# One product of a selective scan moved to GpSimd, and the scan's input moved to PSUM

## The edit

State times C is issued on GpSimd instead of VectorE, in place in `ring` as before. u*B goes to PSUM banks 2 and 3, one place instead of three; the scan reads it there and writes `ring`. So u*B waits for the scan of the state before, and the scan now waits for the `ring` buffer to be free. The sum over states of both groups uses banks 0 and 1, and later users of banks 2 and 3 wait for the group's last scan. VectorE's order alternates u*B and scan; GpSimd's order gets 32 products, two or more of them ahead of its small work for A's norms.

```diff
@@ Rings.take @@
         if kind == "sum_s":
 
             self.sums[g] = bank
+            self.at[ring] += GB
+            self.tenant[BXB:BXB + GB] = [("bx", g, 0)] * GB
             unit = ("y", g, 0)
@@ ORDER @@
-        "A.conv B.conv A.norm A.scale A.x1 B.norm B.x1 B.scale A.z*3 B.z A.dtend B.z*2 A.bx*2 A.rec A.bx A.hc "
-        "A.rec*2 A.hc A.bx A.hc A.rec A.hc A.bx A.rec A.bx A.hc A.rec A.bx A.hc A.rec A.bx A.hc A.rec A.bx A.hc "
...
+        "A.conv B.conv A.norm A.scale A.x1 B.norm B.x1 B.scale A.z*3 B.z A.dtend B.z*2 A.bx A.rec A.bx A.rec A.bx "
...
+        "A.bx A.rec A.bx A.rec A.bx A.rec A.bx A.rec B.dtend B.bx A.y B.rec B.bx A.wout*3 B.rec B.bx A.norm "
+        "A.scale B.rec B.bx B.rec B.bx B.rec B.bx A.gu B.rec B.bx A.gu*2 B.rec B.bx A.gu A.dn B.rec B.bx A.dn*2 "
...
     POOL_: in_order(
-        "A.norm B.norm A.setup*2 A.norm*2 B.norm*2 A.x5 A.norm B.x5 B.norm")}
+        "A.norm B.norm A.setup*2 A.hc*16 B.hc*2 A.norm B.hc*7 A.norm B.hc*7 B.norm*2 A.x5 A.norm B.x5 B.norm")}
@@ views @@
+        def bx_in_psum():
+
+            return P[:, BXB:BXB + 2, :].rearrange("p k n -> p (k n)")[:, 0:NPAD]
@@ tensor: bank_of @@
+                    elif kind == "bx":
+                        pe.wait_ge(s_h.sem, s_h.at(g))
@@ vector @@
-                    if j >= NRING:
-                        dve.wait_ge(s_add.sem, j - NRING + 1)
-                    T.tensor_tensor(padded(ring[:, j % NRING, :]), toks(zu[g][:, :, :]), b_or_c(j, 0), ALU.mult
-                                    ).then_inc(s_bx.sem, 1)
+                    if j:
+                        dve.wait_ge(s_h.sem, j)
+                    T.tensor_tensor(padded(bx_in_psum()),
+                                    toks(zu[g][:, :, :]), b_or_c(j, 0), ALU.mult).then_inc(s_bx.sem, 1)
                 elif kind == "rec":
 
                     j = S * g + k
                     dve.wait_ge(s_bx.sem, j + 1)
                     dve.wait_ge(s_ab.sem, MD * (j + 1))
-                    v = ring[:, j % NRING, :]
-                    T.tensor_tensor_scan(v, abar[:, j % NABAR, :], v, 0.0, ALU.mult, ALU.add).then_inc(s_h.sem, 1)
-                elif kind == "hc":
-                    j = S * g + k
-                    dve.wait_ge(s_h.sem, j + 1)
-                    v = padded(ring[:, j % NRING, :])
-                    T.tensor_tensor(v, v, b_or_c(j, 1), ALU.mult).then_inc(s_hc.sem, 1)
+                    if j >= NRING:
+                        dve.wait_ge(s_add.sem, j - NRING + 1)
+                    T.tensor_tensor_scan(ring[:, j % NRING, :], abar[:, j % NABAR, :], bx_in_psum(), 0.0, ALU.mult, ALU.add
+                                         ).then_inc(s_h.sem, 1)
@@ gpsimd @@
+                elif kind == "hc":
+
+                    j = S * g + k
+                    pool.wait_ge(s_h.sem, j + 1)
+                    v = padded(ring[:, j % NRING, :])
+                    Q.tensor_tensor(v, v, b_or_c(j, 1), ALU.mult).then_inc(s_hc.sem, 1)
```

More of the change, by code:

```diff
@@ L52 @@
 NABAR, NRING, NBC, NGE = 3, 3, 4, 2
+BXB = 2
 SPC = 30.0
@@ L163 @@
     DVE_: in_order(
-        "A.conv B.conv A.norm A.scale A.x1 B.norm B.x1 B.scale A.z*3 B.z A.dtend B.z*2 A.bx*2 A.rec A.bx A.hc "
-        "A.rec*2 A.hc A.bx A.hc A.rec A.hc A.bx A.rec A.bx A.hc A.rec A.bx A.hc A.rec A.bx A.hc A.rec A.bx A.hc "
-        "A.rec A.bx A.hc A.rec A.bx A.hc A.rec A.bx A.hc A.rec A.bx A.hc A.rec A.bx A.hc A.rec A.bx A.hc A.rec "
-        "A.bx A.hc A.rec B.dtend A.hc B.bx*2 A.y B.bx B.rec A.wout B.hc A.wout*2 B.rec A.norm B.bx B.hc A.scale "
-        "B.rec B.hc B.bx B.rec B.hc B.bx B.rec A.gu B.hc B.rec A.gu B.bx B.hc A.gu B.rec A.gu B.bx B.hc B.bx A.dn "
@@ L169 @@
[L169 to L173, removed]
@@ L174 @@
-        "B.gl*3 A.eo B.b2*3 B.w2 B.gl*4 B.eo B.w1 B.eo B.gl*2 B.eo B.gl*3 B.w1 B.eo B.gl B.eo B.gl*2 B.eo B.w2 "
-        "B.gl*5 B.eo B.gl B.w2 B.eo*5"),
+        "A.conv B.conv A.norm A.scale A.x1 B.norm B.x1 B.scale A.z*3 B.z A.dtend B.z*2 A.bx A.rec A.bx A.rec A.bx "
+        "A.rec A.bx A.rec A.bx A.rec A.bx A.rec A.bx A.rec A.bx A.rec A.bx A.rec A.bx A.rec A.bx A.rec A.bx A.rec "
+        "A.bx A.rec A.bx A.rec A.bx A.rec A.bx A.rec B.dtend B.bx A.y B.rec B.bx A.wout*3 B.rec B.bx A.norm "
@@ new lines @@
+        "A.scale B.rec B.bx B.rec B.bx B.rec B.bx A.gu B.rec B.bx A.gu*2 B.rec B.bx A.gu A.dn B.rec B.bx A.dn*2 "
+        "B.rec B.bx A.norm A.x3 A.scale B.rec B.bx B.rec B.bx A.qp*3 B.rec B.bx B.rec B.bx B.rec B.bx A.S B.rec "
+        "B.bx A.S*7 B.rec A.pl B.y A.w1 A.pl B.wout A.w1 B.wout*2 B.norm B.scale A.sum B.gu*4 B.dn A.sum B.dn*2 "
+        "B.norm A.ow*3 B.scale B.x3 B.qp*3 B.S*4 A.m2 B.S*2 A.m2 B.S*2 A.m2 A.norm B.pl A.scale A.xs A.gate A.top "
+        "A.cbt A.b2*3 B.sum B.pl A.w1 A.eo*3 A.w1 B.sum A.eo*2 B.ow*3 A.eo B.m2*3 B.norm A.eo B.scale A.eo*2 B.xs "
@@ L176 @@
+        "A.eo B.gate B.w2 A.eo B.top B.gl*3 B.cbt B.gl*3 A.eo B.b2*3 B.w2 B.gl*4 B.eo B.w1 B.eo B.gl*2 B.eo "
+        "B.gl*3 B.w1 B.eo B.gl B.eo B.gl*2 B.eo B.w2 B.gl*5 B.eo B.gl B.w2 B.eo*5"),
     POOL_: in_order(
-        "A.norm B.norm A.setup*2 A.norm*2 B.norm*2 A.x5 A.norm B.x5 B.norm")}
+        "A.norm B.norm A.setup*2 A.hc*16 B.hc*2 A.norm B.hc*7 A.norm B.hc*7 B.norm*2 A.x5 A.norm B.x5 B.norm")}
 PLACES = place_banks()
@@ L210, in pieces @@
         done += step
-MEMSETS = 15
+MEMSETS = 16
 TOKEN_LOADS = sum(len(list(pieces(L * b, NP))) + len(list(pieces(L * b + NP, NTXT))) for b in range(GB))
@@ L403, in padded, with b_or_c @@
             return slot.rearrange("p (m b l) -> p m b l", m=MD, b=GB)[:, :, :, 1:LP]
+        def bx_in_psum():
+            return P[:, BXB:BXB + 2, :].rearrange("p k n -> p (k n)")[:, 0:NPAD]
+        def b_or_c(j, part):
+            row = bc[:, j % NBC, part * N:part * N + N]
+            return tok(row).unsqueeze(1).to_broadcast([128, MD, GB, L])
         def expert(x):
@@ L916, in plus_psum @@
                                 ).then_inc(evac.sem, 1)
-            def b_or_c(j, part):
-                row = bc[:, j % NBC, part * N:part * N + N]
-                return tok(row).unsqueeze(1).to_broadcast([128, MD, GB, L])
             def per_token(v):
@@ L966, in _ @@
                 T.memset(v, 1.0).then_inc(s_memset.sem, 1)
+            zeros += [bx_in_psum().rearrange("p (a l) -> p a l", l=LP)[:, :, 0:1]]
             for v in zeros:
```

## What the kernel has to compute

```python
dt = jax.nn.softplus(jnp.einsum('blr,dr->bld', dt_in, W_dt) + b_dt)
A = -jnp.exp(A_log)
A_bar = jnp.exp(dt[..., None] * A)
Bx = (dt * z)[..., None] * Bm[:, :, None, :]
def comb(e1, e2):
    a1, b1 = e1
    a2, b2 = e2
    return (a1 * a2, a2 * b1 + b2)
_, h = jax.lax.associative_scan(comb, (A_bar, Bx), axis=1)
y = jnp.einsum('blds,bls->bld', h, Cm) + D_skip * z
```

## Where the time went without the edit

| What | Before |
|---|---|
| time, median of 3 | 412.48 us (412.23 to 412.55) |
| span of the profiled execution, slowest core | 410.6 us |
| TensorE / VectorE / ScalarE / GpSimd busy | 339.2 / 253.8 / 167.1 / 25.9 us |
| scan, L1079, x32 | 61.4 us, mean 1923 ns |
| u*B, L1071, x32 | 32.6 us, mean 1023 ns |
| state times C, L1084, x32 | 33.0 us, mean 1032 ns |
| sum over states, L572, x128 matmuls | 65.7 us, mean 645 ns |
| VectorE busy in 80:100, 100:120, 140:160 us | 20.00, 19.41, 19.57 us |
| TensorE busy in the same stretches | 14.57, 9.54, 17.64 us |
| TensorE busy in 220:410 us | 180.63 of 190 us |

### One profiled run, no edit

The page is one execution under the profiler, slowest core; times in us unless marked ns, Lnnn a source line. Parts: engine busy times, 40 slices in busy tenths (PEclk is TensorE's granted clock), DMA queues, the critical chain, the costliest instruction groups (busy, mean ns, idle before and its releaser), DMA issues.

```text
span 410.6 us, 4768 instructions; the slowest of 8 cores (393.6 to 410.6 us)
## 1 busy us (share of the span) xinstructions
PE 339.2 (83%) x1758; PEld 225.6 (55%) x1758; DVE 253.8 (62%) x424; ACT 167.1 (41%) x333; POOL 25.9 (6%) x34
## 2 busy tenths in 40 slices
PE   4489948575475996885789999998799999989997
PEld 4335424132142462543464476566688967788997
DVE  2430299999989999999774155046526420466662
ACT  1013775834052432560450104611747523097670
POOL 0132000000003002000020002000200010200000
PEclk9755977958968999797795579759599999999999
DMA  7799565455523454440000000000022210003320
GB/s 176 201 294 316 94 89 86 73 79 79 81 35 56 65 59 61 48 55 0 2 1 2 0 0 2 0 2 0 0 76 80 59 57 2 1 0 91 124 80 22
DMA packets 15855, 26.13 MB, mean 64 GB/s; under 512 B 1812, under 2 KB 12480, under 8 KB 15832
## 3 DMA queue, kind: packets, MB, share of 16 engines
q1 hardware_dynamic: 15832, 25.82, 29.5%
HBM read 25.12 MB, written 0.51 MB: 62 GB/s over the span
## 4 chain that ended last, share of the span: by engine, by line
PE 53%; DVE 27%; issue 9%; ACT 6%; DMA 2%; SPq 1%; POOL 0%; DVEq 0%; ACTq 0%
PE P L507 12%; DVE ring L1079 11%; PE P L512 8%; PE P L513 8%; DVE ring L1084 4%; DVE ring L1071 3%; DVE mf L1127 2%; PE P L572 2%; PE P L709 2%; PE P L734 2%; PE P L733 2%; PE P L732 2%; ACT abar L742 2%; PE P L657 2%; PE P L710 2%
## 5 line engine op out<-in xcount | busy, mean ns | idle before, releaser
L572 PE MATMUL P<-ring,ident 128*128 128x423 f32 x128 | 65.7, 645 | 35.0 <-DVE ring L1084 34.8
L742 ACT ACTIVATE abar<-dt,negA 128x282 f32<-128x282 f32 x96 | 43.5, 521 | 58.4 <-DVE ring L1079 46.5
L572 PEld LDWEIGHTS P<-ring,ident 128*128 128x128 f32 x128 | 26.0, 223 | 65.3 <-DVE ring L1084 49.0
L1079 DVE TENSOR_TENSOR_SCAN ring<-abar,ring 128x852 f32<-128x852 f32 x32 | 61.4, 1923 | 0.0
L1084 DVE TENSOR_TENSOR ring<-ring,bc 128x846 f32<-128x846 f32 x32 | 33.0, 1032 | 0.1
L742 ACT ACTIVATE ge<-P,vec 128x282 f32<-128x282 f32 x48 | 24.2, 511 | 20.6 <-PE P L713 20.6
L1071 DVE TENSOR_TENSOR ring<-zu,bc 128x846 f32<-128x846 f32 x32 | 32.6, 1023 | 0.0
L1183 POOL TENSOR_TENSOR sm<-sm,half 128x6 f32<-128x6 f32 (+1 forms) x8 | 10.2, 1279 | 283.2 <-DVE sm L890 141.9
L507 PE MATMUL P<-ew,ge 128*128 128x192 f32 (+1 forms) x144 | 25.3, 329 | 0.1
L1127 DVE TENSOR_REDUCE mf<-P 71x6 f32<-71x846 f32 (+1 forms) x16 | 15.8, 1028 | 15.5 <-PE P L621 15.5
L507 PEld LDWEIGHTS P<-ew,ge 128*128 128x128 f32 (+1 forms) x144 | 20.3, 161 | 3.6 <-issue 1.0
(11 more groups left out here) (186 smaller groups left out, 648.0 us busy)
## 6 DMA issues: line engine op xcount, KB each, us to landing
bc<-state_rows SPq DMA_DIRECT2D x32, 282.0 KB, 4.9
ew<-in_ew SPq DMA_DIRECT2D x6, 768.0 KB, 4.7
ew<-in_ew SPq DMA_DIRECT2D x6, 576.0 KB, 4.0
w_mw<-in_mw SPq DMA_DIRECT2D x1, 768.0 KB
pT<-in_cw SPq DMA_DIRECT2D x2, 288.0 KB, 3.8
w_mw<-in_mw SPq DMA_DIRECT2D x1, 576.0 KB
w_wgf<-in_wgf SPq DMA_DIRECT2D x1, 512.0 KB, 5.8
w_wup<-in_wup SPq DMA_DIRECT2D x1, 512.0 KB, 6.8
```

Source lines behind the costliest of these rows:

```text
L572: last = mm(P[:, bank + i, 0:YW], ident[:, :], h[:, YW // L * i:YW // L * (i + 1), 1:LP], start=(k == 0), stop=(k == S - 1))
L742: return nc.scalar.activation(out_, in_, func, **kw)
L1079: T.tensor_tensor_scan(v, abar[:, j % NABAR, :], v, 0.0, ALU.mult, ALU.add).then_inc(s_h.sem, 1)
```

## Expected

VectorE was taken to bound the kernel between 60 and 200 us, TensorE beyond. 412.5 - 10 (first scan) + 1 (last state's latency) - 6 (second scan) = 397.5, say 398 us, range 389 to 412.

## Timing with the edit

Slower: a run takes 7.8% more time than it did.

The changed kernel takes 445.31 us (median of 6; 444.22 to 445.85), the kernel before 412.91 us in the same runs: ratio 1.0784, 95% interval 1.0762 to 1.0806. It is 32.4 us slower.

The account below looks back on a forecast made before the run.

Parts of the forecast that it names:

- The step that failed: In the first scan, u*B and state-times-C exclude each other: 1.02 + 2.05 = 3.07 us, taken as 3.1 us a state.
- strongest way to slower: GpSimd wins the port at each scan's end, u*B and scan queue behind: 5.0 us a state, 440 us; slower had 0.20.
- The exclusion itself: State-times-C on GpSimd and u*B, both inputs in SBUF, exclude each other; the scan, one SBUF input, runs beside GpSimd.
- small sign in the trace before: The same GpSimd power took 1.61 us beside VectorE's two-input SBUF products and 0.85 us elsewhere.
- GpSimd's speed: State-times-C on GpSimd: 846 columns take about 2.05 us, or 2.7 us if the whole is scaled by columns.
- 0.1 us added for hand-overs: Per state, two exposed hand-overs, as u*B waits for the scan ahead and the scan for u*B, with one PSUM place.
- 10 were forecast: The first scan saves 16 x 0.63 = 10 us, taking 3.1 us a state instead of 3.73.
- 1 us given back: GpSimd's longer latency at the last state gives back 1 us of the first scan's saving.
- 6 us forecast for the second scan: Second scan, woven into the first group's attention: of 15 us of product removed, 6 us were counted as saved.
- never idle: VectorE is never idle between 60 and 200 us, where it bounds the kernel.
- adverse case: GpSimd goes first at each scan's end: 20 us lost in the first scan, some 8 in the second, 440 us.

## Review

### Why the prediction was wrong

**The main cause.** The kernel became slower by 32 us because GpSimd's product with C and VectorE's u*B, which both read two inputs from SBUF, exclude each other, and GpSimd goes first. Both wait for the end of the same scan; GpSimd starts 0.02 to 0.03 us ahead in all 30 states in which both are released together, and u*B then takes 2.70 to 2.72 us instead of 1.05. The scan can't start before u*B is done, so VectorE, rid of a product of 1.03 us, waits 1.66 us for the same product on GpSimd: 4.77 us a state of the first scan instead of 3.73. With one added wait on GpSimd, by which u*B goes first, and nothing else changed, u*B is back at 1.05 us, a state takes 3.11 us and the kernel 402.6 us, 10.3 us under the kernel before and 42.7 us under the change.

**The step that failed.** The prediction of 398 us rested on one step: u*B and the product exclude each other, "1.02 + 2.05 = 3.07 us", taken as 3.1 us a state. With the scan of 1.92 us to fit in as well, that sum holds only if u*B goes first and the product overlaps the scan. Nothing in the change put them in this order: the diff shows both waiting on the same semaphore at the same value. The prediction named the other order as its strongest way to slower, 5.0 us a state and 440 us, and gave it 0.20; measured were 4.77 us and 445.3 us, outside the range of 389 to 412. That 440 lies so near is in part luck: it counted 20 us lost in the first scan, where 15.6 were, and 8 in the second, where 20.9 were.

**The exclusion itself** was read rightly from a small sign in the trace before, a power on GpSimd that took 1.61 us beside VectorE's two-input products and 0.85 elsewhere. It showed that the two engines shut each other out, and not who comes first when both are released together. By the Trainium skill, page "SBUF — State Buffer", section "Who interferes with whom", a VectorE instruction with two SBUF inputs contends with a GpSimd instruction that reads SBUF, and "Issue order, not op shape, decides who blocks." The traces agree on both: u*B lost 1.66 us when GpSimd was 0.02 us ahead, and the product grew from 1.83 to 2.54 us when VectorE's instruction was 0.17 us ahead.

**GpSimd's speed** was right and slightly too careful: 2.05 us estimated from a 192-column addition and two casts, 1.83 us measured for 846 columns. GpSimd was not too slow.

**The PSUM place.** The 0.1 us added for hand-overs was a little small. With both products on VectorE and u*B in PSUM, a state took 3.93 us instead of 3.73 and the kernel 418.2 us (ratio 1.0095, about 4 us). With the product on GpSimd and u*B first, a state took 3.11 us, against 3.1 taken in the prediction. Writing to PSUM has no cost of its own to speak of (1.05 us against 1.02). What the PSUM input buys is that the scan runs beside GpSimd: with u*B left in SBUF and the product on GpSimd, the scan took 3.44 us and the kernel 429.0 us.

**The two scans.** With u*B first, the first scan stretch gains 9.3 us against the kernel before, where 10 were forecast. The 1 us given back for GpSimd's longer last product measured 1.5 us: that product shuts out VectorE's u of group B (2.55 us instead of 1.04), in the change and with u*B first alike. The 6 us forecast for the second scan, woven into attention, are not there. With u*B first it takes 88.1 us on the slowest core, against 90.2 before, but 88.1 to 96.7 us over the eight cores, against 90.2 to 94.0 before. On that slowest core VectorE was busy for 71.7 us of the stretch instead of 84.6, and idle for 16.4 instead of 5.6, with its longest waits for ScalarE and TensorE: the removed work was mostly turned into idle time. VectorE was busy for nearly all of both scans before, but not "never idle", as the prediction had it: it waited 2.5 us between 60 and 200 us.

In the change the second stretch lost 20.9 us, where the adverse case had counted 8. About half, 10.6 us, is VectorE's longer busy time (84.6 to 95.2 us), and 10.2 us are more idle time; its waits for TensorE grew from 3.9 to 10.8 us. TensorE was busy 81.6 us there instead of 70.5 for almost the same number of matmuls, at a granted clock of 0.74 instead of 0.85 (0.73 to 0.75 on four cores read, of both dies, against 0.81 to 0.85 before). How much of the idle time is due to that clock, and how much to work held back behind the stalls in VectorE's fixed order, no run separates. The one added wait on GpSimd, though, brought the stretch from 109.5 to 113.2 us over the cores down to 88.1 to 96.7. The 7.0 us by which the stretch after the second scan is shorter in the change go with the granted clock of the two cores compared (0.90 against 0.87) and are no gain of the change: over all cores it is 189.2 to 207.1 us before and 189.4 to 200.1 after.

### What to carry to other kernels

- When work moves to GpSimd beside a VectorE chain, list for each VectorE instruction how many inputs it has in SBUF, and then look who is released together with GpSimd's instruction. Two instructions that exclude each other and wait for the same event need an order made on purpose.
- Order them so that the instruction on the critical path goes first and the other falls beside one that doesn't conflict (here the scan with one input in PSUM). A wait more, on the engine with time to spare, was worth 42.7 us here.
- An instruction of an unchanged shape whose mean grew from 1.02 to 2.60 us wasn't given more work: its recorded length includes the time for which it is shut out. Look for what another engine started just before it.
- Read a stage whose end hangs on TensorE over all eight cores before a few us of it are put down to a change. Here one kernel alone had 189.2 to 207.1 us in the same stretch.

### What the runs showed of the hardware

- GpSimd and VectorE, both waiting for the end of one VectorE instruction, start 0.02 to 0.03 us apart with GpSimd ahead, in all 30 cases of the changed kernel's trace: a VectorE instruction released by its own predecessor isn't first by being on the same engine.
- The shut-out lasts nearly the whole GpSimd instruction: 1.66 us of 1.83, and 0.56 of 0.73 with a third of the columns. Counted from u*B's own start, 0.02 us after GpSimd's, it ends both times about 0.15 us before the end of GpSimd's record.
- The scan instruction is shut out as the products are: 3.44 us beside GpSimd with both inputs in SBUF, 1.93 us with one of them in PSUM.
- GpSimd's product costs (1.83 - 0.73) / 564 columns = 1.95 ns a column and a fixed 0.18 us, an estimate from the two sizes run, for a product in place with a broadcast C row.
